# Two pages' numbers in one register load, the weight trail copied by ScalarE alone, and the first pairs loaded ahead of the rows

**Profiler page.** How to read it: one execution, slowest core, us unless ns; L and a number is a source line. 1 busy time by engine, 2 the same in 40 slices (tenths; PEclk the granted TensorE clock), 3 DMA queues, 4 the chain that set the end, 5 groups by cost and what they waited for, 6 DMA issues and landing times. The chain is left out here.

```text
span 1293.7 us, 22590 instructions
## 1 busy us (share of the span) xinstructions
PE 1100.2 (85%) x6065; PEld 920.9 (71%) x6065; DVE 902.4 (70%) x2105; ACT 548.2 (42%) x1309; POOL 836.6 (65%) x1035
## 2 busy tenths in 40 slices
PE   4898899999998999899999999348888888888885
PEld 2687787778776788777877777247777777777774
DVE  5667688888874898889888878426666666566664
ACT  3233333333331656665655656623333333333331
POOL 2866467767765679798988989725555555555552
PEclk9898999999999899888999999569999999999998
DMA  8999867767767768666776764023333333333200
GB/s 296 351 391 368 231 152 160 174 150 156 176 132 209 244 212 247 200 206 209 215 227 199 229 193 158 18 64 110 115 118 116 113 119 116 124 119 112 77 3 2
DMA packets 108534, 220.20 MB, mean 170 GB/s; under 512 B 19586, under 2 KB 24706, under 8 KB 108416
## 3 DMA queue, kind: packets, MB, share of 16 engines
q1 hardware_dynamic: 79520, 155.95, 36.9%
q0 software_dynamic: 28896, 62.79, 19.0%
HBM read 129.79 MB, written 103.05 MB: 180 GB/s over the span
## 5 line engine op out<-in xcount | busy, mean ns | idle before, releaser
L1419 PE MATMUL bank<-w_hi,xT_hi 128*128 128x512 f32 x624 | 260.8, 418 | 23.7 <-DVE gate_in L1057 19.7
L1419 PE MATMUL bank<-w_hi,xT_lo 128*128 128x512 f32 x624 | 251.5, 403 | 0.0
L1419 PE MATMUL bank<-w_lo,xT_hi 128*128 128x512 f32 x624 | 250.8, 402 | 0.0
L781 POOL DMA_INDIRECT out_rows<-page_out,row_of x106 | 107.5, 1014 | 184.9 <-DVE page_out L1399 171.3
L1579 PE MATMUL bank<-wV_trail,pageT_hi 128*128 x848 | 167.3, 294 | 3.1 <-issue 3.1
L1419 PEld LDWEIGHTS bank<-w_hi,xT_hi 128*128 128x128 f32 x624 | 121.7, 195 | 51.1 <-DVE gate_in L1057 23.3
L1419 PEld LDWEIGHTS bank<-w_hi,xT_lo 128*128 128x128 f32 x624 | 121.6, 195 | 27.8
L1419 PEld LDWEIGHTS bank<-w_lo,xT_hi 128*128 128x128 f32 x624 | 122.0, 196 | 23.9 <-issue 0.5
L768 POOL DMA_INDIRECT page_x<-out_rows,row_of x106 | 108.3, 1021 | 42.1 <-issue 42.1
L1579 PEld LDWEIGHTS bank<-wV_trail,pageT_hi 128*128 128x128 f32 x848 | 131.8, 191 | 3.6 <-issue 3.5
L630 POOL DMA_INDIRECT agg<-messages_out,target x40 | 65.3, 1632 | 88.6 <-DVE target L1165 52.2
(11 more groups left out here) (194 smaller groups left out, 2754.8 us busy)
## 6 DMA issues: line engine op xcount, KB each, us to landing
agg<-b_all SPq DMA_DIRECT2D x20, 1024.0 KB, 6.8
xT_in<-in_xT SPq DMA_DIRECT2D x79, 256.0 KB, 3.3
x_in<-in_x SPq DMA_DIRECT2D x79, 256.0 KB, 3.4
agg_in<-agg SPq DMA_DIRECT2D x79, 256.0 KB, 4.1
out_rows<-x SPq DMA_DIRECT2D x79, 256.0 KB, 4.7
lead_rows<-base_gate SPq DMA_DIRECT2D x35, 512.0 KB, 4.1
lead_in<-lead_rows SPq DMA_DIRECT2D x35, 512.0 KB, 5.6
slots<-page_meta SPq DMA_DIRECT2D x1, 4480.0 KB, 23.8
```

Of the source, the lines that this page charges most:

```text
L781: pool.indirect_dma_start(out=out, out_offset=bass.IndirectOffsetOnAxis(ap=row_of[:, s:s + 1], axis=0), in_=page_out[s % 3][:, :], in_offs ...
L1419: last = nc.tensor.matmul(ps, a[:, c, :], b[:, c, :], start=n == 0, stop=n == len(terms) - 1)
```

**Timings so far.**

| what | value |
|---|---|
| median of three runs | 1299.64 us |
| the profiled execution, its own time | 1295.39 us |
| its span, first to last instruction | 1293.7 us |
| TensorE / VectorE / ScalarE / GpSimd busy over the span | 1100.2 / 902.4 / 548.2 / 836.6 us |
| page loop, 900 to 1000 us: TensorE, VectorE, ScalarE, GpSimd busy | 82.95, 60.60, 33.91, 51.46 us |
| granted TensorE clock there, as a share of full speed | 1.00 |
| 200 to 300 us and 500 to 600 us: TensorE busy, granted clock | 94.58 us at 0.98; 92.22 us at 0.91 |
| 830 to 845 us, between the layers: TensorE busy, granted clock | 0.59 us of 15.00, 0.50 |
| output products (4 matmuls) of two pages in turn begin at | 911.66 and 915.62 us |
| gather of `page_meta`: issued, landed | 839.79 us, 8.19 us later |
| rows of page 0 transposed from, `pageT_lo` of page 0 computed | 853.86 us, 855.78 us |
| load of ScalarE's table for SiLU | 1.28 us at 856.96 us |

**Task.**

```python
# x: (10000, 512); src, dst, edge_weight: 5000 edges
xn  = layernorm(x)
out = relu(segment_sum((xn @ w1)[dst] * edge_weight[:, None], src, n) + b1)
trans, gate = xn @ w2 + b2, sigmoid(xn @ w3 + b3)
x = x + trans + gate * (out - trans)

xn = layernorm(x)
w, topi = softmax(top2(xn @ Wg))
for e in range(8):                      # W, V: (8, 512, 64); W2: (8, 64, 512)
    h = silu(xn @ W[e]) * (xn @ V[e])
    y = y + gw[:, e] * (h @ W2[e])      # gw: the two weights of the row, 0 elsewhere
x = x + y
```

**Patch.** The three numbers of a page stand side by side in `pair_i` (it is laid out page by page), and one register load fetches those of two pages into six registers, of which there are two sets; this is done on every second page. The load for pages 0 and 1 stands ahead of the transposes of `page_meta` and ahead of the waits for the first rows. ScalarE copies all 24 entries of the trail, VectorE none. After these copies ScalarE runs one SiLU of two columns into `b_mean`, a result that nothing reads.

```diff
@@ -28,7 +28,6 @@
 
 TRAIL = (0, 1, 2, 3, 4, 5, 6, 7, 0, 4, 7, 2, 5, 0, 3, 6, 1, 4, 6, 0, 2, 4, 1, 3, 5, 7, 1, 5, 2, 6, 3, 7)
 HALFWAY = 4
-ON_SCALAR = 17
 
 
 def after(eng, sem, count):
@@ -236,7 +235,7 @@
         page_out = [sb(f"page_out{i}", [P, D], F32, early) for i in range(3)]
         page_x = [sb(f"page_x{i}", [P, D], F32, early) for i in range(EARLY_PAGES)]
         row_of = sb("row_of", [P, PAGES], I32, early)
-        pair_i = sb("pair_i", [1, 3, PAGES], I32, early)
+        pair_i = sb("pair_i", [1, PAGES, 3], I32, early)
         early.close()
         dense.close()
         paged = ExitStack()
@@ -945,8 +944,10 @@
             act_e.wait_ge(a_moments, TILES)
             act_e.wait_ge(x1_rdy, TILES)
             wait_parts(act_e, WVB)
-            for at in range(NE, NE + ON_SCALAR):
+            for at in range(NE, ENTRIES):
                 nc.scalar.activation(wVt[:, at, :, :, :], wVt[:, TRAIL[at], :, :, :], ACT.Copy).then_inc(trail_laid, 1)
+
+            nc.scalar.activation(b_mean[:, :], b_sum[:, :], ACT.Silu)
             act_e.wait_ge(row_rdy, 1)
             nc.scalar.activation(tables[:, :, :], p_meta[:, 0:META * PAGES].rearrange("p (f s) -> p f s", f=META),
                                  ACT.Copy).then_inc(tables_rdy, 1)
@@ -1350,12 +1351,7 @@
             dve.wait_ge(page_ps, 1)
             nc.vector.tensor_scalar(page_i[:, :], p_class[0:PAGES, 2:3], float(NO_PAGE), None, ALU.add).then_inc(page_rdy, 1)
             for e in range(3):
-                nc.vector.tensor_copy(pair_i[:, e, :], p_class[0:1, P * (e + 1):P * (e + 1) + PAGES]).then_inc(pair_rdy, 1)
-            dve.wait_ge(x1_rdy, TILES)
-            dve.wait_ge(w_hi, WVB - W1 + 1)
-            dve.wait_ge(w_lo, WVB - W1 + 1)
-            for at in range(NE + ON_SCALAR, ENTRIES):
-                nc.vector.tensor_copy(wVt[:, at, :, :, :], wVt[:, TRAIL[at], :, :, :]).then_inc(trail_laid, 1)
+                nc.vector.tensor_copy(pair_i[:, :, e], p_class[0:1, P * (e + 1):P * (e + 1) + PAGES]).then_inc(pair_rdy, 1)
 
             for i in range(X1_RING):
                 dve.wait_ge(x1_st[i], 16 * ((TILES + X1_RING - 1 - i) // X1_RING))
@@ -1551,23 +1547,21 @@
                 done = nc.tensor.matmul(p_class[0:1, P * (e + 1):P * (e + 1) + PAGES], class_cols[:, 1 + e:2 + e],
                                         in_class[:, :], start=True, stop=True)
             done.then_inc(page_ps, 1)
-            pe.wait_ge(page_meta_ld, 16)
-            by_field = page_meta[0:PAGES, :].rearrange("p (s f) -> p s f", f=META)
-            for f in range(META):
-                done = nc.tensor.transpose(p_meta[:, f * PAGES:(f + 1) * PAGES], by_field[:, :, f],
-                                           ident[0:PAGES, 0:PAGES])
-            done.then_inc(meta_ps, 1)
-
             def page_transpose(s):
                 if s < PAGES:
                     pe.wait_ge(page_ld[s % PAGE_RING], 16 * (s // PAGE_RING + 1))
                     after(pe, pageT_lo, s - 1)
                     transposed(p_pageT[s % 2], page_x[s % PAGE_RING]).then_inc(pageT_ps, 1)
 
-            def pair_of(s):
-
-                return [pe.value_load(pair_i[0:1, e, s:s + 1], min_val=0, max_val=last) for e, last in
-                        enumerate((NE - 1, NE - 1, ENTRIES - 2))]
+            pair_regs = [[ctx.enter_context(pe.register(f"pair{i}_{e}")) for e in range(6)] for i in range(2)]
+
+            def pairs_of(s):
+
+                n = min(2, PAGES - s)
+                regs = pair_regs[s // 2 % 2][0:3 * n]
+                pe.reg_load(regs, pair_i[0:1, s:s + n, 0:3])
+                values = [pe.snap(reg, min_val=0, max_val=last) for reg, last in zip(regs, (NE - 1, NE - 1, ENTRIES - 2) * n)]
+                return {s + i: values[3 * i:3 * i + 3] for i in range(n)}
 
             def hidden_products(s, pair):
 
@@ -1598,20 +1592,26 @@
                 done.then_inc(y_ps, 1)
 
             pe.wait_ge(pair_rdy, 3)
+            pairs = pairs_of(0)
+            pe.wait_ge(page_meta_ld, 16)
+            by_field = page_meta[0:PAGES, :].rearrange("p (s f) -> p s f", f=META)
+            for f in range(META):
+                done = nc.tensor.transpose(p_meta[:, f * PAGES:(f + 1) * PAGES], by_field[:, :, f],
+                                           ident[0:PAGES, 0:PAGES])
+            done.then_inc(meta_ps, 1)
             wait_parts(pe, WOB)
             pe.wait_ge(trail_laid, ENTRIES - NE)
             pe.wait_ge(tables_rdy, 1)
             pe.wait_ge(row_rdy, 1)
             page_transpose(0)
             page_transpose(1)
-            pairs = {0: pair_of(0), 1: pair_of(1)}
             hidden_products(0, pairs[0])
             for s in range(PAGES):
                 page_transpose(s + 2)
                 if s + 1 < PAGES:
                     hidden_products(s + 1, pairs[s + 1])
-                    if s + 2 < PAGES:
-                        pairs[s + 2] = pair_of(s + 2)
+                    if s % 2 == 0 and s + 2 < PAGES:
+                        pairs.update(pairs_of(s + 2))
                 h_transpose(s)
                 if s > 0:
                     experts_out(s - 1, pairs.pop(s - 1))
```

**Predicted.** The prediction took TensorE in the page loop to bound the last 430 us. It summed 1299.6 - 67 (loop) - 7 (between the layers) + 7 (clock) to about 1233 us, and predicted 1232 us, range 1220 to 1246.

**Outcome.** Change in run time: -7.5%.

The changed kernel takes 1202.12 us (median of four runs, 1199.2 to 1204.13) beside 1299.37 us for the kernel before: a ratio of 0.925, 95% interval 0.9218 to 0.9282. The forecast was 1232 us, from 1220 to 1246: the direction held, but the gain is 97 us where 67 were expected.

What follows compares the result with a forecast made beforehand.

Steps and rivals of the forecast that it cites:

- the three loads were the gap, and would nearly vanish: Page loop, before the hidden values' transpose: three register loads cause TensorE's 0.67 us gap per page; one load for two pages nearly removes it.
- a page would then take what TensorE was busy, 3.3 us: Page loop: without the gap a page takes TensorE's busy time, 3.3 us in place of 3.96; other engines need at most 2.7.
- residue: Page loop: some 4 us of gaps expected to remain out of 71 us (106 times 0.67).
- some 1.2 us of the loads is covered by matmuls handed over ahead: Page loop: of 1.85 us of register loads a page, some 1.2 us runs behind matmuls already handed over.
- The price of a six-register load, 0.7 to 1.5 us: Page loop: one load for two pages, with work on six registers, takes 0.7 to 1.5 us every second page.
- Seven microseconds between the layers: Between the layers: 7 us gained, 4 from an earlier page-table gather without VectorE's copies, the rest from fewer loads before the first hidden product.
- A slower clock in a fuller loop, 7 us: Page loop: with TensorE over 90% busy the granted clock is 0.91 to 1.00; 2% less gives back 7 us.
- Six numbers fetched one after another, about 1354 us: Page loop, way to a slower kernel: six fetches of 0.62 us leave a 2.5 us gap per two pages; slower had chance 0.03.

**Why the gain was 97 us and not 67.**

**The main cause: register loads in TensorE's instruction stream.** The loads of the page numbers held up the stream that hands matmuls over, and this set the pace of the page loop. Before, a page took 3.97 us, of which the three single loads took 1.85 us of TensorE's sequencer (the part that reads the instruction stream) and some 2.05 us were left for handing over 22 matmuls and their weight loads. With the six-register load and the table laid out for it put into the old kernel, and nothing else changed, it took 1204.95 us beside 1296.36, and its page loop fell from 416.7 to 327.6 us, exactly as in the full change. That is 89 of the 97 us. With no load in the loop at all, and with it no register work ahead of the products (pages then use wrong experts), the loop took 317.0 us.

**That the three loads were the gap, and would nearly vanish: right.** Idle time ended by "issue" ahead of the transpose of the hidden values fell from 63.2 us to 0.5 us, and that of its weight loads from 84.5 to 6.8 us.

**That a page would then take what TensorE was busy, 3.3 us: wrong, and the main miss.** The prediction took 82.95 us of busy time in 100 us for the work in a page (3.29 us), and the 0.67 us of idle time for all that could be won. Measured, the same matmuls without loads take 3.02 us. The row of a hidden product lasts 0.28 us, but twelve of them without a break take 1.44 us, 0.12 each. When the stream breaks, rows no longer overlap: the last one ahead of the gap runs on alone, and along the chain the two transposes behind it take 0.41 us instead of 0.22, the four output products 1.05 instead of 0.94. All this counts as busy. So the loads cost 0.95 us a page, not 0.67, and 0.28 us times 105 is 29 us; a larger residue than counted (below) takes back 7 of these, which leaves the 22 us by which the loop's gain was put too low. The trace of the kernel before held the right figure: its hidden products took 0.12 us each along the chain, its page transposes 0.11 (four in 0.44), and its output products followed each other by 0.23 us (904.06 and 904.29 us), so 12 x 0.12 + 4 x 0.23 + 6 x 0.11 is an estimate of 3.02 us. Where the three loads were set apart in the page, the profile showed more busy time (89.23 us in 100) and the kernel took 1314.16 us, 1.45% more than before.

The Trainium skill, page "Perfetto Trace Analysis", in its opening note on judging how close a kernel is to its roofline, says that matmul busy time "is a bad metric, because matmuls are pipelined". This case agrees: TensorE's busy time fell from 1100.2 to 1075.9 us with the same 6065 matmuls.

**That some 1.2 us of the loads is covered by matmuls handed over ahead: right as a reading of one page, wrong as a rule.** If a load cost only what exceeds such a lead, three loads of 0.62 us in three places should cost nothing; with them a page took 4.13 us instead of 3.97. What fits instead is a page's total: 2.05 us of handing over and the loads, against 3.02 us of matmuls. With one load of three registers (0.89 us) on every page this total is about equal to the matmuls, and the kernel took 1201.95 us, the same as with six registers on every second page. This account is argued rather than shown: it was 0.17 us too low for the three loads set apart until a longer load was added to it, and 0.4 us too low for two pages with six single loads in one place (8.39 us at full clock).

**The price of a six-register load, 0.7 to 1.5 us: right in the median only.** The load took 1.20 us in the median and register work 0.13 us, but through nearly all of the loop every second load took 1.5 to 1.9 us, mostly some 1.8, which is outside the range (1.77, 1.83 and 1.81 us for three of them), and those between them 0.8 to 1.2 us. The residue was put at 4 us and is 10.6 us: where it was looked at, gaps stand behind the long loads alone, once in four pages. The two sets of registers take turns in the same way, but the long loads may have another cause; no run settles it.

**Seven microseconds between the layers: right.** The first hidden product starts 7.1 us sooner. VectorE's copies lengthened one scatter of GpSimd from 0.96 to 4.99 us; with ScalarE doing all copies and the loads as before, the scatter took 0.96 us and the kernel 1292.89 us, 3.5 us less. The Trainium skill, page "SBUF — State Buffer", section "SBUF: two separate sides", warns that a VectorE copy from SBUF to SBUF can lock GpSimd out of writing the descriptors of its DMAs. The trace agrees: the scatter took 4.03 us longer beside 4.28 us of copies. The other 3 us came from making six single loads into one, as good as nothing from moving it ahead of the rows: with the load still behind the first page transposes, the wait ahead of the first hidden product was already 0.25 us instead of 3.12.

**A slower clock in a fuller loop, 7 us: wrong.** The granted clock was 1.00 at 99.03 us of busy time in 100. It fell where TensorE stood idle: with six single loads in one place and gaps of 2.4 us, stretches of 20 us from 900 to 1100 us had 0.83 to 0.91, and output products took 0.63 us instead of 0.39.

**Six numbers fetched one after another, about 1354 us: it didn't happen.** The one load took 1.20 us, not 3.7. A kernel with six single loads in that place, on every second page, took 1354.62 us, and its gap of 2.4 us is the 2.5 us that had been counted. That the times agree so closely is in part luck: the count took 3.3 us for a page's matmuls, which take 3.02, and left out the low clock behind the gaps.

In sum: the loop gave 89 us where 67 were counted, the clock took nothing where 7 us were set aside, and the stretch between the layers gave the 7 us expected. That is 29 of the 30 us between forecast and result.

**What to carry to other kernels.**

Where an engine's instruction stream reads registers in a loop, add up the sequencer's time in one turn, handing over and loads together, and compare it with the engine's work back to back; moving loads about did not make the loop faster here (it became 4% slower), fetching several numbers at once did. Take the work of TensorE in a loop from a stretch without gaps, such as the distance between starts of matmuls that follow each other, and not from busy time: beside a gap, busy time holds part of what the gap costs.

**What the runs showed of the hardware.**

- A register load from SBUF by TensorE's sequencer took 0.30 us for one number, 0.89 us for three and 1.20 us for six (medians). With the register work behind it that is 0.62, 0.32 and 0.22 us for each number: one load of three is dearer than a single one, and cheaper than three.
- Loads of six ranged from 0.82 to 1.86 us, and through nearly all of the loop a long one (1.5 to 1.9 us) and a short one (0.8 to 1.2 us) took turns. Of three single loads set apart in a page the longest took 0.30 to 0.57 us in ten pages in turn. Neither is explained.
- With gaps of TensorE of some 2.4 us in every 8 to 10 us its granted clock was 0.83 to 0.91 in the stretches from 900 to 1100 us; with gaps of 0.67 us in every 4 us it was 1.00.
- Registers that pick the weights cost the sequencer time too: some 0.5 us a page in rows of 0.03 to 0.05 us, all gone in the kernel whose numbers don't change from page to page.
